# Two batches of a six-stage decoder on one core: from lockstep to a planned order, one batch behind the other

**Trace summary.** The page is one execution under the profiler, slowest core; times in us unless marked ns, Lnnn a source line. Parts: engine busy times, 40 slices in busy tenths (PEclk is TensorE's granted clock), DMA queues, the critical chain, the costliest instruction groups (busy, mean ns, idle before and its releaser), DMA issues.

```text
span 1041.5 us, 24217 instructions
## 1 busy us (share of the span) xinstructions
PE 901.1 (87%) x10183; PEld 621.8 (60%) x10215; DVE 615.6 (59%) x1335; ACT 393.1 (38%) x726; POOL 77.8 (7%) x167
## 2 busy tenths in 40 slices
PE   3879888999998986789878797889999989668995
PEld 2654635777777476258556455367777766443864
DVE  3796944566564356743667878356656553747245
ACT  2642224655651213033345322265555411310531
POOL 2021100000000010000111102000000000000011
PEclk9995999999999998579889779999999999985989
DMA  8000000000000000000010000000000000000000
GB/s 220 3 4 2 1 1 1 2 1 2 1 2 2 1 1 1 1 2 4 1 50 4 2 2 0 1 2 1 2 2 1 2 1 1 1 1 1 4 2 21
DMA packets 14565, 9.06 MB, mean 9 GB/s; under 512 B 5817, under 2 KB 13782, under 8 KB 14454
## 3 DMA queue, kind: packets, MB, share of 16 engines
q1 hardware_dynamic: 14006, 7.40, 2.7%
q10 hardware_dynamic: 256, 0.05, 0.0%
q0 software_dynamic: 192, 0.01, 0.0%
HBM read 6.41 MB, written 1.05 MB: 7 GB/s over the span
## 4 chain that ended last, share of the span: by engine, by line
PE 71%; DVE 17%; ACT 5%; issue 4%; DMA 1%; POOL 1%; SPq 0%; DVEq 0%; ACTq 0%; POOLq 0%
PE PS L520 58%; PE PS L734 10%; DVE mx L1606 2%; PE PS L606 2%; ACT arena_q L1231 1%; DVE bn L1365 1%; DVE mx L1422 1%; DVE arena_w L1427 1%; DVE x_tm L1375 1%; DVE arena_q L1438 1%; ACT arena_w L1142 1%; DVE arena_q L1443 1%; POOL rstd L453 1%; DMA arena_w<-in_table_sel 1%; ACT arena_q L1080 1%
## 5 line engine op out<-in xcount | busy, mean ns | idle before, releaser
L520 PE MATMUL PS<-arena_q 128*32 128x64 f32 (+7 forms) x3136 | 238.0, 367 | 21.1 <-ACT arena_q L1080 5.1
L520 PEld LDWEIGHTS PS<-arena_q 128*32 128x32 f32 (+3 forms) x3136 | 132.3, 153 | 82.1 <-issue 30.7
L520 PE MATMUL PS<-arena_w,arena_q 128*64 128x128 f32 (+3 forms) x3200 | 157.4, 266 | 7.2 <-issue 2.9
L1080 ACT ACTIVATE arena_w<-PS 128x512 f32<-128x512 f32 x180 | 107.9, 600 | 146.5 <-PE PS L734 127.3
L520 PEld LDWEIGHTS PS<-arena_w,arena_q 128*64 128x64 f32 (+3 forms) x3200 | 119.7, 125 | 44.0 <-issue 40.4
L1492 DVE TENSOR_REDUCE mx<-PS 128x2 f32<-128x1332 f32 x64 | 98.9, 1546 | 70.4 <-PE PS L520 70.4
L734 PE MATMUL PS<-table,arena_w 128*128 128x128 f32 (+1 forms) x768 | 112.9, 283 | 5.8 <-ACT arena_w L1080 5.8
L1179 ACT ACTIVATE arena_w<-PS,nb 128x666 f32<-128x666 f32 x128 | 104.1, 814 | 5.7 <-DVE nb L1494 3.9
L734 PEld LDWEIGHTS PS<-table,arena_w 128*128 128x128 f32 (+1 forms) x768 | 82.0, 143 | 29.6 <-issue 16.1
L1080 ACT ACTIVATE arena_q<-PS 128x512 f32<-128x512 f32 (+6 forms) x60 | 40.8, 709 | 146.9 <-PE PS L520 139.5
L451 POOL TENSOR_TENSOR veps<-mv,epsilon 128x4 f32<-128x4 f32 x36 | 7.2, 201 | 799.7 <-DVE mv L1369 778.4
(11 more groups left out here) (248 smaller groups left out, 1241.6 us busy)
## 6 DMA issues: line engine op xcount, KB each, us to landing
x_tm<-in_x SPq DMA_DIRECT2D x4, 256.0 KB, 5.6
c_w<-in_L_ffn_weights SPq DMA_DIRECT2D x2, 512.0 KB, 6.9
out_x<-result SPq DMA_DIRECT2D x4, 256.0 KB, 2.7
table<-in_table SPq DMA_DIRECT2D x1, 834.0 KB, 4.8
arena_w<-in_table SPq DMA_DIRECT2D x1, 576.0 KB, 7.2
b_wkv<-in_L_xattn_Wkv SPq DMA_DIRECT2D x1, 512.0 KB, 6.9
c_tm<-in_ctx SPq DMA_DIRECT2D x4, 77.0 KB
arena_w<-in_L_ffn_W_fc SPq DMA_DIRECT2D x1, 256.0 KB, 5.4
```

The costliest lines, as they stand in the source:

```text
L520: return pe.matmul(out_, lhsT, rhs, start=start, stop=stop, skip_group_check=True)
L1080: return act.activation(dst, src, ACT.Copy)
```

**Timings so far.**

| what | value |
|---|---|
| times of three runs | 1062.01, 1048.32, 1060.91 us, median 1060.91 us |
| the profiled execution's own time, and its span | 1043.33 us, 1041.5 us |
| mean granted TensorE clock | 0.915 of full speed |
| DVE (VectorE), ACT (ScalarE), POOL (GpSimd) busy | 59%, 38%, 7% of the span |
| instructions | 24,217 |

**Reference program.**

```python
x = _layernorm(x + _L0_attn_ref(x, ...))             # A: 16-head window attention + 8-head attention to 64 latents
x = _layernorm(x + _L0_xattn_ref(ctx_1024, x, ...))  # X: 8 heads of 64, keys = 512 tokens + 154 rotated context rows
x = _layernorm(x + _L0_ffn_ref(x, ...))              # C: 32 small expert MLPs, the best one per token
x = _layernorm(x + _L1_attn_ref(x, ...))             # D: one-head causal attention
x = _layernorm(x + _L1_xattn_ref(x, ctx_1024, ...))  # E: 16 heads of 8 over the 154 context rows
x = _layernorm(x + _L1_ffn_ref(x, ...))              # F: MLP with weights in {-1, 0, 1}, exact GELU, a layernorm inside
```

**Modification.** The loops over turns are unrolled in Python on every engine. Each engine's steps of one stream are a generator that yields a planned time ahead of each step; `side_by_side` issues the steps of both streams, over both turns, in the order of their planned times, the second stream's shifted by `LAG` = 31.15 us and the second turn's by `LENGTH` = 444 us. These times exist only when the program is built: they set the order on an engine, no wait. The semaphores and the data that each step waits for stay the same, except that turns are now constants. In stage C the chunks are taken in pairs: two float32 products, then the two bfloat16 masks. TensorE's program is shown whole; those of the other engines have the same form.

```diff
+XT = 8.9
+LAG = 31.15
+LENGTH = 444
+
+
+def side_by_side(program):
+
+    streams = [program(s) for s in range(STREAMS)]
+    due = [next(p) + LAG * s for s, p in enumerate(streams)]
+    while min(due) < math.inf:
+        s = due.index(min(due))
+        due[s] = next(streams[s], math.inf) + LAG * s
+
+
 def build(nc, io, out):
...
+            turn = [0] * STREAMS
...
+            def program(s):
+                for turn[s] in range(TURNS):
+                    at = turn[s] * LENGTH
+                    yield at
+                    turn_in(s)
+                    yield at + 3.2
+                    qk(s)
+                    yield at + 7
+                    latent_qkv(s)
+                    yield at + 13
+                    window_v(s)
+                    yield at + 18
+                    gates(s)
+                    for v in range(14):
+                        if v < 12:
+                            yield at + 22.7 + 4.9 * v
+                            a_scores(v, s)
                         if 1 <= v <= 12:
+                            yield at + 23.7 + 4.9 * v
                             a_turn(v - 1, s)
-                        if v < 12:
-                            a_scores(v, s)
                         if v in (5, 9):
                             window_rsum(v // 4, s)
                         if v in (6, 10):
+                            yield at + 24.7 + 4.9 * v
                             window_values(v // 4, s)
                         if v == 11:
                             latent_values(0, s)
                         if v >= 11:
+                            yield at + 25.2 + 4.9 * v
                             latent_values(v - 10, s)
-
-                for s in both:
+                    yield at + 98.3
                     latent_out(s)
-                for s in both:
                     turn_ctx(s)
-                for s in both:
+                    yield at + 100.5
                     ctx_keys(s, False)
                     out_a(s)
-                for s in both:
+                    yield at + 105
                     ctx_keys(s, True)
-                for s in both:
+                    yield at + 111
                     ctx_values(s)
-                for s in both:
+                    yield at + 114
                     turn_rows(INNER, 3, s)
-                x_products(1, 0)
-                x_products(1, 1)
-                x_products(2, 0)
-                x_products(3, 0)
-                x_products(2, 1)
-                x_rows(0, 0)
-                x_products(3, 1)
-                for k in range(2 * XU + 3):
-                    u, s, v, o = k // 2, k % 2, (k - 1) // 2, (k - 1) % 2
-                    if k and u < XU:
-                        x_rows(u, s)
-                    if v % NT == 1 and v > NT:
-                        x_spread(v // NT - 1, o)
-                    if k == 2 * XU + 2:
-                        x_spread(XG - 1, s)
-                    if 1 <= v <= XU:
-                        x_values(v - 1, 0, o)
-                    if 1 <= u <= XU:
-                        x_turn(u - 1, 1, s)
-                    if 1 <= v <= XU:
-                        x_values(v - 1, 1, o)
-                    if 1 <= u <= XU:
-                        x_turn(u - 1, 2, s)
-                    if 0 <= v < XU:
-                        x_turn(v, 0, o)
-                x_spread(XG - 1, 1)
-                for s in both:
+                    for k in (1, 2, 3):
+                        yield at + 112 + 5 * k
+                        x_products(k, s)
+                    for u in range(XU + 1):
+                        slot = at + 133 + XT * u
+                        if u < XU:
+                            yield slot
+                            x_rows(u, s)
+                        if u:
+                            yield slot + 1.7
+                            x_turn(u - 1, 1, s)
+                            yield slot + 3.3
+                            x_turn(u - 1, 2, s)
+                            yield slot + 5.6
+                            if u % NT == 1 and u > NT:
+                                x_spread(u // NT - 1, s)
+                            x_values(u - 1, 0, s)
+                            yield slot + 6.9
+                            x_values(u - 1, 1, s)
+                        if u < XU:
+                            yield slot + 8.2
+                            x_turn(u, 0, s)
+                    yield at + 283
+                    x_spread(XG - 1, s)
+                    yield at + 285.5
                     out_b(s)
-
-                for s in both:
+                    yield at + 293.8
                     turn_rows(5, 4, s)
+                    yield at + 295
                     logits(s)
                     for c in range(2):
+                        yield at + 296 + c
                         hidden_product(c, s)
-                for s in both:
+                    yield at + 298.3
                     turn_onehot(s)
-                for c in range(EC):
-                    if c >= 2:
-                        for s in both:
-                            hidden_product(c, s)
-                    for s in both:
+                    yield at + 300.4
+                    hidden_mask(0, s)
+                    biases_c(s)
+                    hidden_mask(1, s)
+                    for c in range(2, EC, 2):
+                        yield at + 298 + 2.4 * c
+                        hidden_product(c, s)
+                        hidden_product(c + 1, s)
                         hidden_mask(c, s)
-                    if c == 0:
-                        for s in both:
-                            biases_c(s)
-                for s in both:
+                        hidden_mask(c + 1, s)
+                    yield at + 319.5
                     out_c(s)
                     e_context(s)
-                for s in both:
+                    yield at + 332
                     turn_rows(6, 5, s)
-                    if s == 1:
-                        d_scores(0)
+                    yield at + 333.5
                     d_products(s)
-                d_scores(1)
-                for s in both:
+                    yield at + 338.5
+                    d_scores(s)
+                    yield at + 349
                     d_turn(s)
+                    yield at + 352.5
                     out_d(s)
-                for s in both:
+                    yield at + 359.5
                     turn_rows(7, 6, s)
+                    yield at + 361
                     e_queries(s)
-                for t in range(NT):
-                    for k in range(2):
-                        for s in both:
-                            e_rows(t, k, s)
-                for s in both:
+                    for i in range(2 * NT):
+                        yield at + 363 + 2.2 * i
+                        e_rows(i // 2, i % 2, s)
+                    yield at + 382.5
                     e_turn_max(s)
-                for s in both:
+                    yield at + 384
                     e_rest(s)
-                for s in both:
+                    yield at + 387
                     e_scores(0, s)
-                for t in range(NT):
-                    for s in both:
+                    for t in range(NT):
+                        yield at + 390.5 + 6.5 * t
                         e_values(t, s)
-                    if t < NT - 1:
-                        for s in both:
+                        if t < NT - 1:
+                            yield at + 394.3 + 6.5 * t
                             e_scores(t + 1, s)
-                for s in both:
+                    yield at + 414
                     out_e(s)
-                for s in both:
+                    yield at + 421.7
                     turn_rows(8, 7, s)
+                    yield at + 423
                     f_hidden(s)
-                for s in both:
+                    yield at + 431.5
                     f_turn(s)
+                    yield at + 435.5
                     out_f(s)
+
+            side_by_side(program)
```

SyncE's part:

```diff
-            with sp.Fori(0, TURNS - 1) as turn:
+            for turn in range(TURNS):
                 for s in range(STREAMS):
-                    sp.wait_ge(gate[s].sem, gate[s].at(turn, 1))
-                    stream_in(turn + 1, s)
-                for s in range(STREAMS):
+                    if turn < TURNS - 1:
+                        sp.wait_ge(gate[s].sem, gate[s].at(turn, 1))
+                        stream_in(turn + 1, s)
                     stream_out(turn, s)
-            for s in range(STREAMS):
-                stream_out(TURNS - 1, s)
```

More of the change, by code:

```diff
@@ L16 @@
 from contextlib import ExitStack
+import math
 import numpy as np
@@ new lines, in tokens, with turn_rows @@
+            def tokens(s, t):
+                return xT[s][:, W + t * P:W + (t + 1) * P]
+            def turn_rows(k, ln, s):
+                pe.wait_ge(normed[s].sem, normed[s].at(turn[s], ln))
```

(262 more changed lines are left out.)

1475 lines of the change are left out of this document (635 added, 840 removed).

**Estimate beforehand.** TensorE was taken to bound the kernel, busy 901.1 of 1041.5 us. Idle filled -75, lagging end +20, clock -25 and mask pairs -1 sum to -81 us, from 1060.91 to about 980 us, range 948 to 1025 us.

**After the run.** New time over old: 1.1343, so slower.

The change made the kernel slower: 1184.64 us (1182.31 to 1186.71, four runs) against 1054.62 us for the kernel before (1043.97 to 1062.01, four runs), a ratio of 1.1343 with a 95% interval of 1.1285 to 1.14. The ratio compares fast runs only, and of the kernel before the runs of 1060.91 and 1062.01 us are slow ones, over 1.5% above its fastest, so it is larger than the quotient of the two medians. The prediction was 980 us, range 948 to 1025 us.

What follows compares the result with a forecast made beforehand.

Steps and rivals of the forecast that it cites:

- of the 114 us idle some 75 would be filled by the other batch: TensorE's idle time outside the first 80 us: the lagged batch's heavier work meets thin stretches and turns overlap, -75 us.
- the lagging batch alone at the end costs 20 us: End of the kernel: the second batch runs alone for up to the lag of 31 us, a loss of about 20 us.
- a fuller TensorE keeps its clock and gives back 25 us: TensorE's clock, mean 0.915: at most 77 us hang on it, a third counted as gain, 25 us.
- the pairs of masks are worth a microsecond: Masks taken in pairs in stage C: a gain of about 1 us.
- no order can shorten stage X: Stage X: TensorE has no idle time at full clock there, so reordering cannot shorten it.
- where the planned times are off, a step that is not ready holds up ready work: Fixed order on each engine, strongest way to a slower kernel: 2 us lost in some 50 places, giving 1080 us.

**Why the prediction was wrong.**

The main cause of the loss is the merged order with its lag. With the lag cut from 31.15 to 4.45 us and nothing else, the kernel took 1078.62 us in place of 1184.64; with the old order of the two batches in the otherwise changed program it took 1044.9 us, the time of the kernel before within half a per cent. Two batches 31 us apart are in different stages. They fill each other's waits less well, and each engine, which takes its steps in turn, keeps one batch's ready step behind a long or waiting step of the other: a product of stage D waits 6.4 us behind the other batch's products, 7.31 us of them in stage C; the other batch's residual then waits 9.6 us behind the first one's; and a maximum of stage E stands behind 6.2 us of masks, which leaves TensorE idle for 7.09 us.

- That of the 114 us idle some 75 would be filled by the other batch: this is the step that failed. TensorE's idle time rose by 112.8 us, from 140.4 to 253.2. The argument took the idle time of the kernel before for time that nobody filled. But its two batches in the same stage already filled each other's waits, and well. Over one turn TensorE is idle 142.4 us with one batch alone (a run with the second batch left out), 59.5 us with two in step and 110.4 us with two 31 us apart. In stage E TensorE waits for VectorE's row maxima 22.4 us in two turns with one batch alone, so two batches have some 44.8 us to hide: in step, 3.6 us of it stayed open, with the lag 34.8 us. In step, TensorE's scores for one batch, some 1.45 us at a time, fall into VectorE's 1.45 us of maxima for the other. A batch in another stage brings steps of other lengths, which leave such waits open and stand in the way besides. That what was left idle before was mostly the chain from stage to stage is an argument, not shown; D with the lag takes 50.8 and 56.8 us, where it took 37.8 us for either of two batches in step.
- That the lagging batch alone at the end costs 20 us: too small. The second batch's last product ended 38.5 us after the first's, 7.5 us before: 31.0 us, the whole lag.
- That a fuller TensorE keeps its clock and gives back 25 us: the engine became emptier, its mean clock fell from 0.915 to 0.888, and the same matmuls took 28.6 us more. The lower clock is not the main cause: over the first turn the mean clock is 0.90 in both kernels, and of the 55.4 us that the first batch's turn grew 50.8 are idle time. Nor did the clock go by how full the engine was over the run: an order looked for with measured durations at the same lag had 0.916 with TensorE busy for 81% of the span, the kernel before 0.915 with 87%.
- That the pairs of masks are worth a microsecond, with nothing counted for unrolling: not contradicted, and too small to be told apart from noise. All of the change without the new order ran at 0.9958 (0.9915 to 1.0002) of the kernel before.
- That no order can shorten stage X: its middle is full at full clock in both traces. It can be lengthened, though: from the end of A to the end of X the first batch took 220.3 us in place of 206.1.
- That, where the planned times are off, a step that is not ready holds up ready work, and 2 us in each of some 50 places would make 1080 us: this is a part of what happened, sized too low, and the way to a slower kernel was given a chance of 0.06. It was also taken too narrowly, as a matter of wrong planned times. An order looked for with measured durations at the same lag took 1138.98 us (one run): better by 45.7 us, and still 91 us over the kernel before.

The Trainium skill, page "Perfetto Trace Analysis", section "Optimization Strategy", says that interleaving regimes with different most-contended engines may improve performance. In this case the runs go the other way: the further apart the stages of the two batches (a lag of 4.45, 22.25, 31.15 us), the slower (1078.62, 1139.6, 1184.64 us).

What stays open: how much of the loss is blocked steps and how much waits that the other batch no longer fills; what lengthens X and F, which lost as much as D and E; whether some order at a lag of 31 us beats the kernel before; and where the 34 us between the lag of 4.45 us and the old order lie.

**What to carry to other kernels.**

Before counting on idle time that another stream could fill, measure one stream alone: if the limiting engine idles far more with one stream than with two in step (142.4 against 59.5 us of a turn here), the twin in the same stage is already a good filler, and a lag puts that at risk (110.4 us here). Look at the clock of both runs when comparing their lengths: alone, it was 0.74 over that turn, in step 0.90. An order merged from two single-stream plans has to be judged with each engine's queue in it: a long step (7 us of products, 6 us of masks) placed between two short steps of the other stream's chain lengthened that chain here. A lag also cost its own length once, at the end (31.0 us).

**What the runs showed of the hardware.**

With one batch alone TensorE ran at a mean granted clock of 0.761 (a mean over stretches at its two levels, 1.2 and 2.4 GHz), against 0.915 with two batches in step, and the same float32 matmul of stage C (128 by 128 weights, 512 columns, 32 records in one run and 64 in the other) took 931 ns there and 640 ns in the change. This, and 304.1 us in which TensorE was idle, are why a program with half the matmuls took 886.25 us, far more than half the time. The Trainium skill, page "TensorE: Matmul & The Clock Gate", section "What's actually happening", says that the throttled state is the default and that activity releases it. The run with the least TensorE work agrees: 66% of its span was busy, and its mean clock was the lowest. Among the others the mean clock does not follow the busy share of the whole span: 0.915 at 87% in step, 0.906 at 85% with a lag of 4.45 us, 0.916 at 81% with the lag of the change and another order, 0.888 at 79% in the change.

TensorE's matmuls of both, grouped by form (busy us, mean ns of one, idle before it); first one batch alone, then the change:

```profile
L544 PE MATMUL PS<-xT,c_w 128*128 128x512 f32 x32 | 25.2, 931 | 0.0
```

```profile
L544 PE MATMUL PS<-xT,c_w 128*128 128x512 f32 x64 | 33.4, 640 | 0.0
```
